# A decoder layer on eight cores: the first chunk of the time mix in plain fp32, tile by tile, and the hand-over from channel mix to attention tile by tile

## The edit

In the first chunk the keys and values are multiplied in plain fp32 (one matmul call for each block, not three), from weights and mixed inputs that aren't split; the weight panels are split later, for the other chunks. Statistics, scales, normalisation and transposes of that chunk go tile by tile; the shift reads the transposed input straight from PSUM with its own table (`before_gain`), and the copy `hT` of that chunk is dropped but for one column. The second chunk's high parts are made ahead of the third's normalisation on ACT, and the loads are reordered. At the end of the channel mix the statistics go by one tile instead of three and one; the context product is put between and behind the transposes; the low part of an attention weight panel, the first quantisation and the addition of the bias come later.

```diff
-    stream = [("w", K), ("w", V), ("m", 0), ("w", KEY0)]
+    stream = [("m", 0), ("w", KEY0)]
...
-    LN_GROUPS = [(0, 3), (3, 4)]
+    LN_GROUPS = [(0, 1), (1, 2), (2, 3), (3, 4)]
...
     def mx_part(c, n):
+        if c == 0:
+            return mx_first[:, n * CH:(n + 1) * CH]
...
             load_x(0)
+            for i, n in enumerate((K, V)):
+                sp.dma_start(w_first[i][:, :, :], source[n]).then_inc(first_in[i], 16)
+            load_x(1)
+            sp.dma_start(real[:, :], t["real"]).then_inc(real_in, 16)
+            load_x(2)
             load_raw(0)
             load_raw(1)
-            load_x(1)
-            sp.dma_start(real[:, :], t["real"]).then_inc(real_in, 16)
-            load_raw(2)
-            load_x(2)
-            load_raw(3)
             sp.dma_start(w_recept[:, :, :], source[R]).then_inc(recept_in, 16)
             load_x(3)
-            load_raw(4)
+            load_raw(2)
...
+            def tm_first_scales():
+
+                for i in range(KT):
+                    pool.wait_ge(first_var, 2 * i + 2)
+                    ins = g.tensor_tensor(sc[:, 2, i:i + 1], sc[:, 4, i:i + 1], half[:, 0:1], ALU.pow)
+                    if i % 2 == 0:
+                        link.mark(ins)
+                        link.settle()
+                        ins = g.tensor_tensor(sc[:, 3, i:i + 1], sc[:, 2, i:i + 1], sc[:, 5, i:i + 1], ALU.mult)
+                    ins.then_inc(first_scale, 1)
...
-            tm_scales(0)
+            tm_first_scales()
             tm_scales(1)
...
             layernorm_scales(0, LN_GROUPS, xa_stats, Chain(pool, xa_scales))
-            quantised(0)
             pool.wait_ge(bo_in, 16)
-            pool.wait_ge(xa_norm_done, TT)
+            pool.wait_ge(xa_lo_done, KT)
             for tt in range(TT):
                 g.tensor_tensor(xt[:, 1 + tt, :], xt[:, 1 + tt, :], bo[:, :], ALU.add).then_inc(bo_done, 1)
+            quantised(0)
...
+            def first_high(i):
+                act.wait_ge(first_in[i], 16)
+                s.activation(w_hi[i][:, :, :], w_first[i][:, :, :], ACT.Copy).then_inc(hi_done, 1)
...
+                if c:
+                    act.wait_ge(scale_done, c)
                 for i, tile in enumerate(TILES[c]):
-                    if c == 0 and i % 2:
-
-                        continue
+                    if c == 0:
+                        if i % 2:
+
+                            continue
+                        act.wait_ge(first_scale, i + 1)
                     if c >= PRE:
                         act.wait_ge(xn_done, tile - FIRST_OWN_TILE + 1)
                     s.activation(xi[:, c % 2, i, :], xi[:, c % 2, i, :], ACT.Identity, bias=sc[:, 3, tile:tile + 1],
...
+            def tm_first_parts():
+
+                act.wait_ge(tables_done, 5)
+                for n in range(2 * KT):
+                    if n < KT:
+                        act.wait_ge(T_done, n + 1)
+                    else:
+
+                        act.wait_ge(mx_done, n - KT + 1)
+                    tm_part(0, n)
...
             tm_normalise(0)
-            weight_high(K)
-            tm_transposed(0)
-            tm_highs(0, 0)
-            weight_high(V)
-            tm_parts(0)
-            tm_highs(0, 1)
-            tm_normalise(1)
+            tm_first_parts()
+            first_high(0)
             mags = iter(range(MAGS_TM))
             for c in range(PRE):
                 if c:
                     tm_highs(c, 1)
                 tm_exponentials(c, 0)
                 tm_exponentials(c, 1)
+                if c == 0:
+                    first_high(1)
+                    tm_normalise(1)
                 tm_transposed(c + 1)
                 tm_parts(c + 1)
-                tm_normalise(c + 2)
+                if c:
+                    tm_normalise(c + 2)
                 tm_exponentials(c, 2)
                 if c == 1:
                     weight_high(KEY0)
                 tm_exponentials(c, 3)
                 tm_highs(c + 1, 0)
+                if c == 0:
+                    tm_normalise(c + 2)
                 magnitudes(next(mags))
...
+            dve.wait_ge(tables_done, 4)
+            v.tensor_tensor(before_gain[:, :, :], rest[:, 0:2, :],
+                            vec[:, LNW:LNW + 1, :].broadcast_to([P, 2, KT]), ALU.mult).then_inc(tables_done, 1)
...
+            def tm_first_statistics(i):
+                dve.wait_ge(x0_in[i], 16)
+                stat.mark(v.bn_stats(st[:, i, :], xi[:, 0, i, :]))
+                stat.settle()
+                stat.mark(v.bn_aggr(mv[:, i, :], st[:, i, :]))
+                stat.settle()
+                v.tensor_scalar(sc[:, 4, i:i + 1], mv[:, i, 1:2], 1.0 + EPS_RMS, EPS_RMS * EPS_LN, ALU.mult,
+                                ALU.add).then_inc(first_var, 1)
+                v.tensor_scalar(sc[:, 5, i:i + 1], mv[:, i, 0:1], -1.0, None, ALU.mult).then_inc(first_var, 1)
+
+            def tm_first_normalise(i):
+                dve.wait_ge(first_scale, i + 1)
+                v.tensor_scalar(xi[:, 0, i, :], xi[:, 0, i, :], mv[:, i, 0:1], sc[:, 2, i:i + 1], ALU.subtract,
+                                ALU.mult).then_inc(first_hp, 1)
...
+            def first_low(i):
+                dve.wait_ge(hi_done, i + 1)
+                v.tensor_tensor(w_lo[i][:, :, :], w_first[i][:, :, :], w_hi[i][:, :, :].bitcast(F32),
+                                ALU.subtract).then_inc(lo_done, 1)
+
+            def tm_first_mix(n):
+
+                i, k = n // KT, n % KT
+                dve.wait_ge(part_done, n + 1)
+                a = mx_part(0, n)[:, 1:CH]
+                v.scalar_tensor_tensor(out=a, in0=tm_pT(0, k)[:, 0:CH - 1], scalar=before_gain[:, i, k:k + 1], in1=a,
+                                       op0=ALU.mult, op1=ALU.add).then_inc(mx_done, 1)
+
+            def tm_first_edge():
+
+                for b, ks in ((0, slice(0, 2)), (6, slice(2, 4))):
+                    v.tensor_tensor(hT[:, ks, 0], ps[:, b:b + 2, CH - 1], vec[:, LNW, ks],
+                                    ALU.mult).then_inc(edge_done, 1)
...
-            tm_statistics(0)
+            dve.wait_ge(setup, 1)
+            tm_first_statistics(0)
+            tm_first_statistics(1)
+            tm_first_statistics(2)
+            tm_first_normalise(1)
+            tm_first_statistics(3)
+            tm_first_normalise(3)
+            dve.wait_ge(tables_done, 5)
+            for n in range(2 * KT):
+                tm_first_mix(n)
+            tm_first_edge()
+            tm_statistics(1)
+            first_low(0)
             tm_fade(0)
-            dve.wait_ge(setup, 2)
-            dve.wait_ge(tables_done, 4)
-
-            dve.wait_ge(scale_done, 1)
-            for i in range(1, KT, 2):
-                v.tensor_scalar(xi[:, 0, i, :], xi[:, 0, i, :], sc[:, 2, i:i + 1], sc[:, 3, i:i + 1], ALU.mult,
-                                ALU.add).then_inc(hp_done, 1)
-            weight_low(K)
-            tm_mix(0, range(KT))
-            tm_lows(0, 0)
-            tm_statistics(1)
-            weight_low(V)
-            tm_mix(0, range(KT, SPLITS[0]))
-            tm_lows(0, 1)
-            dve.wait_ge(real_in, 16)
             tm_fade(1)
             tm_chunk_decay(0)
-            tm_statistics(2)
+            first_low(1)
+            dve.wait_ge(real_in, 16)
             tm_recurrence(0, 0)
             tm_fade(2)
             tm_fade(3)
             tm_chunk_decay(1)
-            tm_mix(1, range(SPLITS[1]))
+            tm_mix(1, range(KT))
+            tm_statistics(2)
+            tm_mix(1, range(KT, SPLITS[1]))
             tm_lows(1, 0)
             for c in range(1, PRE):
                 tm_recurrence(c - 1, 1)
...
-            weight_low(O0)
...
-            quantise_up(0)
-            quantise_clamp(0)
+            dve.wait_ge(xa_norm_done, TT)
+            weight_low(O0)
             for k in range(KT):
                 dve.wait_ge(xa_hi_done, k + 1)
                 v.tensor_tensor(xa_lo[:, k, :], xa_pT[k], xa_hi[:, k, :].bitcast(F32),
                                 ALU.subtract).then_inc(xa_lo_done, 1)
             weight_low(O1)
+            quantise_up(0)
+            quantise_clamp(0)
...
+            def tm_first_transposes():
+
+                for i in range(KT):
+                    pe.wait_ge(*((first_hp, i // 2 + 1) if i % 2 else (hp_done, i // 2 + 1)))
+                    for k in range(KT):
+                        ins = transpose(tm_pT(0, k)[:, i * P:(i + 1) * P], xi[:, 0, i, k * P:(k + 1) * P], ident[:, :])
+                        if i == KT - 1:
+                            ins.then_inc(T_done, 1)
...
+                    if m == 0:
+                        pe.wait_ge(first_in[i], 16)
+                    for k in range(KT):
+                        if m == 0:
+                            pe.wait_ge(mx_done, i * KT + k + 1)
+                        ins = mm(out[:, 0:CH], w_first[i][:, k, cols], mx_part(0, i * KT + k), start=k == 0,
+                                 stop=k == KT - 1)
```

(82 more changed lines are left out.)

## The computation

```python
def reference(x, ctx, ...):                       # x (2, 2048, 512), ctx (2, 128, 384)
    x = x + rwkv(layernorm(x))                    # time mix, then channel mix
    x = x + cross_attention(layernorm(x), ctx)    # 16 heads of 64
    return x + ternary_ffn(layernorm(x))          # 512 -> 2048 -> 512

def rwkv(x):
    h = rmsnorm(x, ln1_w); sh = shift(h)          # sh[t] = h[t - 1]
    xk = h * mix_k + sh * (1 - mix_k)             # the same for xv and xr
    k, v, r = xk @ W_key, xv @ W_value, sigmoid(xr @ W_recept)
    x = x + r * wkv_scan(k, v, -exp(decay), first) @ W_out
    h = rmsnorm(x, ln2_w); sh = shift(h)
    xk, xr = ...                                  # mixed like those above
    return x + sigmoid(xr @ W_recept2) * (relu(xk @ W_key2) ** 2 @ W_value2)
```

## Where the time went without the edit

| | |
|---|---|
| median of 3 runs | 434.52 us (434.14 to 436.93) |
| profiled execution | 434.59 us, span of its slowest core 432.6 us |
| PE / DVE / ACT / POOL busy | 89% / 74% / 56% / 29% |
| granted clock by core | 0.944 to 0.985 |
| PE idle until its first transpose | 14.1 us |
| PE granted clock and busy time, 38 to 52 us | 1.00, 14.00 of 14.00 us |
| DVE busy, 52 to 72 us | 18.75 of 20 us |
| DVE busy, 95 to 140 us | 39.46 of 45 us |
| one ACT copy of a 128x512 part out of PSUM, L766 | 630 ns |
| one DVE shift-and-mix of 128x512, L1084 | 630 ns |
| one DVE low part of a weight panel, L1074 | 2305 ns |

### Its profile

The page is one execution under the profiler, slowest core; times in us unless marked ns, Lnnn a source line. Parts: engine busy times, 40 slices in busy tenths (PEclk is TensorE's granted clock), DMA queues, the critical chain, the costliest instruction groups (busy, mean ns, idle before and its releaser), DMA issues.

```text
span 432.6 us, 5296 instructions; the slowest of 8 cores (425.4 to 432.6 us)
## 1 busy us (share of the span) xinstructions
PE 385.7 (89%) x1868; PEld 285.5 (66%) x1874; DVE 318.6 (74%) x553; ACT 243.7 (56%) x456; POOL 125.5 (29%) x142
## 2 busy tenths in 40 slices
PE   0389998999979999899999999978997789999995
PEld 0367886889969646678888878836784347744542
DVE  4698997986999995894939165475698882768662
ACT  1867986667733413956535075235665982536661
POOL 2153035040112225000040000056498871523110
PEclk9988998999998889998999989999998888999999
DMA  7776180603000850744560998321436562000001
GB/s 184 259 194 176 40 237 25 194 2 97 2 1 0 247 193 0 212 158 142 159 228 12 298 309 297 107 96 58 138 98 198 190 199 93 2 0 2 24 24 48
DMA packets 26728, 53.49 MB, mean 124 GB/s; under 512 B 1232, under 2 KB 1616, under 8 KB 26704
## 3 DMA queue, kind: packets, MB, share of 16 engines
q1 hardware_dynamic: 26704, 53.18, 40.2%
HBM read 52.12 MB, written 1.05 MB: 123 GB/s over the span
## 4 chain that ended last, share of the span: by engine, by line
PE 44%; DVE 18%; POOL 13%; ACT 10%; issue 9%; DMA 4%; SPq 0%; POOLq 0%; DVEq 0%; ACTq 0%
PE ps L1791 7%; PE ps L1721 5%; POOL xa_E L685 5%; PE ps L1905 4%; PE ps L1600 4%; PE ps L1595 3%; PE ps L1596 3%; DVE tm_mx L1084 3%; DMA raw<-in_w_down 3%; PE ps L1645 3%; PE ps L1849 3%; PE ps L1766 3%; PE ps L1725 2%; PE ps L1632 2%; POOL ff_wu L670 2%
## 5 line engine op out<-in xcount | busy, mean ns | idle before, releaser
L1595 PE MATMUL ps<-tm_x_hi,w_hi 128*128 128x512 f32 (+2 forms) x160 | 58.0, 375 | 6.8 <-ACT tm_x_hi L781 4.9
L1596 PE MATMUL ps<-tm_x_hi,w_lo 128*128 128x512 f32 (+2 forms) x160 | 56.7, 366 | 0.0
L1074 DVE TENSOR_TENSOR w_lo<-raw,w_hi 128x2048 fp32r<-128x2048 f32 x15 | 34.6, 2305 | 10.7 <-ACT w_hi L730 10.7
L1600 PE MATMUL ps<-tm_x_lo,w_hi 128*128 128x512 f32 (+2 forms) x160 | 39.6, 370 | 2.6 <-DVE tm_x_lo L1091 2.6
L1595 PEld LDWEIGHTS ps<-tm_x_hi,w_hi 128*128 128x128 f32 x160 | 31.9, 199 | 13.4 <-issue 5.7
L730 ACT ACTIVATE w_hi<-raw 128x2048 fp32r<-128x2048 f32 x15 | 28.6, 1916 | 14.8 <-DMA raw<-in_w_recept 5.5
L1596 PEld LDWEIGHTS ps<-tm_x_hi,w_lo 128*128 128x128 f32 x160 | 32.1, 201 | 4.4
L1600 PEld LDWEIGHTS ps<-tm_x_lo,w_hi 128*128 128x128 f32 x160 | 29.0, 203 | 8.1 <-DVE tm_x_lo L1091 3.1
L806 ACT ACTIVATE raw<-raw 128x2048 f32<-128x2048 f32 x12 | 23.0, 1915 | 15.0 <-DMA raw<-in_w_down 15.0
L1084 DVE SCALAR_TENSOR_TENSOR tm_mx<-tm_hT,rest,tm_mx 128x512 f32<-128x512 f32 (+2 forms) x47 | 27.1, 630 | 4.2 <-ACT tm_mx L766 4.2
L685 POOL TENSOR_TENSOR xa_E<-xa_E,sm 128x512 f32<-128x512 f32 x16 | 25.1, 1579 | 13.9 <-DVE sm L1407 13.9
(11 more groups left out here) (229 smaller groups left out, 989.0 us busy)
## 6 DMA issues: line engine op xcount, KB each, us to landing
raw<-in_w_gate SPq DMA_DIRECT2D x8, 1024.0 KB, 7.4
raw<-in_w_up SPq DMA_DIRECT2D x8, 1024.0 KB, 6.5
raw<-in_w_down SPq DMA_DIRECT2D x8, 1024.0 KB, 7.4
raw<-in_w_key SPq DMA_DIRECT2D x5, 1024.0 KB, 8.8
raw<-in_w_value SPq DMA_DIRECT2D x5, 1024.0 KB, 10.2
tm_xi<-in_x SPq DMA_DIRECT2D x2, 1024.0 KB, 12.0
raw<-in_w_q SPq DMA_DIRECT2D x2, 1024.0 KB, 8.2
raw<-in_w_o SPq DMA_DIRECT2D x2, 1024.0 KB, 6.9
```

What stands on the lines that cost most here:

```text
L1074: v.tensor_tensor(w_lo[n % RING][:, :, :], raw[home[i]][:, :, :], w_hi[n % RING][:, :, :].bitcast(F32), ALU.subtract).then_inc(lo_done, 1)
L1595: mm(out[:, 0:N[c]], w_hi[i][:, k, cols], xh[k], start=k == 0, stop=False)
L1596: mm(out[:, 0:N[c]], w_lo[i][:, k, cols], xh[k], start=False, stop=False)
L1600: ins = mm(out[:, 0:N[c]], w_hi[i][:, k, cols], xl[k], start=False, stop=k == KT - 1)
```

## On the chip

Change in run time: -1.2%.

The changed kernel takes 428.84 us (median of 4 runs, 427.21 to 430.92) where the kernel before takes 434.33 us beside it: a ratio of 0.9879, 95% interval 0.9838 to 0.9919, so 5.5 us less. Some executions run in a slower state, with a lower granted clock on one die: the medians here are of all executions of a kernel, the ratios are worked out from the fast ones alone. The profiled execution has a span of 428.0 us on its slowest core (core 3), where before it was 432.6 us (core 4).

The account below looks back on a forecast made before the run. It held that only chunk 0's preparation delays PE's start, with DVE nearly saturated from 52 us on. Sum: 434.5 - 3.5 (first stretch) - 1.5 (hand-over) = 429.5 us, between 425.5 and 433.5.

Parts of the forecast that it names:

- TensorE's first key matmul at 14.3 us: First chunk, prepared tile by tile without splitting a whole panel: first key matmul near 14.3 us, 6.7 us earlier.
- The 0.63 us taken for one copy and one mix: First chunk: one copy and one mix of 0.63 us each between last transpose, near 13 us, and first key matmul.
- 31 us for the plain fp32 blocks: First chunk's 32 blocks on PE: 1.0 us each in plain fp32, some 31 us, against 22.4 us split.
- Second chunk near 48.5 us: Second chunk's keys on PE: start near 48.5 us, 2 us earlier than before.
- The 2 us allowed for half pace: First chunk on PE: 2 us for matmuls at half pace after the idle start.
- VectorE gains more than TensorE, and 3.5 us survive: First stretch: DVE loses 5 us of low parts, starts the recurrence's second half near 48.5 us; 3.5 us survive.
- Hand-over, 1.5 us: Last value matmul to first query matmul, ahead of attention: 11.9 us becomes 9.8 to 11 us, 1.5 us gained.
- The 2 us of waiting: Ahead of attention: normalising the third tile leaves PE some 2 us idle.

## Afterwards

### Why the prediction was right, and which of its steps were not

The forecast was 429.5 us (425.5 to 433.5); 428.84 us was measured. Its sum was 3.5 us from the first stretch (the preparation and the products of the first chunk) and 1.5 us from the hand-over to attention. The first term held (3.0 us), the second was mis-sized (4.0 us), and the total came out near because the two parts together measured less than their sum. That closeness is in part luck.

**The main cause.** Two parts of about the same size make the gain. The new preparation and plain fp32 of the first chunk alone give 431.13 us beside 434.08 us. The new hand-over from channel mix to attention alone gives 430.1 us beside 434.08 us. In the hand-over three waits of TensorE (2.2, 0.7 and 1.2 us on core 4 before) became one of 2.05 us, with the product of the context between and behind the transposes. In the first part VectorE sets the pace: with 4.90 us of low-part subtractions put back on VectorE, and TensorE's early start kept (keys at 13.9 us, second chunk at 47.9 us), the time was 435.62 us beside 434.12 us, and the value matmuls of the second chunk that wait for the recurrence started at 71.9 us, not 67.8 us. But plain fp32 is not shown to be the whole of that part: the tile-by-tile preparation alone, with the products still split and all low parts still on VectorE, gave 432.0 us beside 434.08 us, 2.1 of the 3.0 us.

**TensorE's first key matmul at 14.3 us: right.** It starts at 14.1 us (20.9 before). Preparing the chunk tile by tile while its products stayed split got only to 19.4 us and to 432.0 us beside 434.08 us, since ScalarE had to wait for the key panel, split it for 1.91 us and make eight copies and a high part first. The 0.63 us taken for one copy and one mix are means over three shapes; those of 128x512 took 0.73 and 0.75 us (medians), too little to matter.

**31 us for the plain fp32 blocks: too much.** I took 1.0 us a block from 12 blocks of the output matmuls, which ran at a mean granted clock of 0.87 on that core (4). At 1.00, 16 blocks took 13.97 us, 0.87 us each, 28 us in all. The row of the stretch that I read (us, then busy us of PE, PE's weight loads, DVE, ACT and GpSimd with their counts, granted clock, DMA share, GB/s):

```profile
147.00:159.00 12.00, 11.54 (x24) 5.16 (x25) 11.90 (x13) 6.05 (x6) 4.18 (x5) 0.87 0.81 276
```

A split block is three matmuls started 0.233 us apart, 0.7 us. The Trainium skill, page "FP8 and Floating Point Precision", section "TensorE Precision Notes", says that true fp32 takes four passes through the array; this trace nearly agrees, 0.87 us to 0.233 us is 3.7 to 1.

**Second chunk near 48.5 us: right by errors that cancel.** It starts at 47.4 us (median of the cores, 50.6 before). The terms as I gave them (14.3, 31, 2 and 2 us) add up to 49.3 us, not 48.5. The blocks at full pace were 3 us cheaper, and a wait that I hadn't seen cost 1.0 to 5.0 us, by core: TensorE stands from about 28 to 31 us on until the second chunk is normalised. The 2 us allowed for half pace were right on five cores, where the first half took 15.6 to 17.0 us and the wait 1.0 to 2.6 us; on the other three it took 13.97 us, and the wait 3.9 to 5.0 us. On all eight the transposes of the second chunk start at 31.6 to 33.1 us, when ScalarE has normalised it, whatever the pace of the first half. The three cores with the long wait pay for it behind it, with 3.4 us at a granted clock of 0.50: their second chunk starts at 48.9 to 49.9 us, that of the other five at 46.8 to 47.6 us. The second chunk's x is only there at 20.35 us (core 3), and then four operations on 4 columns hold GpSimd for 6.79 us while VectorE subtracts a panel, scans twice and subtracts another; with VectorE held back the same four took 1.86 us. By the Trainium skill, page "SBUF — State Buffer", section "SBUF: two separate sides", VectorE and GpSimd share a pair of ports as an exclusive lock, which a VectorE operation with two SBUF inputs keeps from a GpSimd operation that reads SBUF. These two runs agree: beside VectorE, the first of the four ended at 25.47 us, VectorE's first subtraction at 25.41 us, and the last at 30.12 us, the second subtraction at 30.06 us.

**VectorE gains more than TensorE, and 3.5 us survive: right.** VectorE starts the second half of the first chunk's recurrence at 46.1 us (median of the cores), 6.3 us earlier; the forecast was 4.1 us. The value matmuls that wait for the recurrence start 3.4 us earlier, and the first part alone is worth 3.0 us. What the prediction left open is where the other 2.9 us went. Not into the wait at 28 us: with that wait removed (the second chunk's x loaded earlier, and the key panel's low part held back) the second chunk started at 44.5 us, but the waiting values at 68.4 us and the time was 429.78 us beside 434.08 us. It went mostly into ScalarE's order. ScalarE normalised the third chunk (in that run after waiting 6.43 us for its scales, core 6) and ran a magnitude pass ahead of the high parts of the second chunk's values, and VectorE waited 2.38 us for them; in the changed kernel itself it waits 2.38 us at the same place on five cores, and before it didn't wait there on any. With those high parts first, on top of the earlier load, that wait was gone, the waiting values started at 66.0 us and the kernel took 426.59 us beside 434.12 us, a ratio of 0.9833.

**Hand-over, 1.5 us: the mis-sized term.** It measured 4.0 us alone. I summed 5.54 us of context product, 2.2 us of transposes and 2 us of waiting to 9.8 to 11 us, and took the middle. The 2 us of waiting were right (2.05 us on every core). The other two terms were busy times, which overlap: from start to start the context product takes 4.8 us (2.6 and 2.2) and the transposes 1.8 us (1.3 and 0.4), 8.6 us with the wait. From the last value matmul to the first query matmul the traces have 12.1 us before (median of the cores) and 9.0 us with the hand-over alone, 3.1 us less; the queries follow without a gap, since the low parts of the transposed input are ready when the context product ends. In the full change it is 9.0 us on four cores and 10.6 us or a little more on the other four, where TensorE's clock fell behind the wait of 2.05 us: the first half of the context product took 3.14 to 4.44 us, partly at a granted clock of 0.50, where it took 2.74 us at 1.00. The timed gain of 4.0 us is 0.9 us above the traces', less than its own uncertainty of about 1.2 us.

**Not settled.** The two parts alone give ratios of 0.9928 and 0.9904, 0.983 multiplied; together they measured 0.9879 (0.9838 to 0.9919), timed apart from the others. Whether 0.4% is lost between them wasn't tried. Nor were the order of the loads, the later statistics of the third chunk, or ScalarE's order without the earlier load tried by themselves.

### What to carry to other kernels

When TensorE gets its data earlier but the engines that feed it don't get less to do, follow the slower engine's queue to the next wait that ends on it: here 4.9 us of VectorE work moved the ratio from 0.988 to 1.002, while 2.9 us of earlier start for TensorE alone brought nothing. Spending TensorE time (0.87 us a block in plain fp32, not 0.7 us split) takes splitting off ScalarE and VectorE at the head of a program, where TensorE would stand idle; that the trade pays by itself isn't shown here (431.13 us with it, 432.0 us with the tile-by-tile preparation alone, intervals that overlap). Add up steps from start to start, not busy times, and look at the granted clock of the row that a cost is read from: 1.0 us a block at 0.87 was 0.87 us at 1.00. In an in-order queue, put what the critical chain needs ahead of what waits for another engine: moving one group of high parts on ScalarE, in the kernel with the earlier load, took the ratio from 0.991 to 0.983.

### What the runs showed of the hardware

A wait of TensorE can cost more than its length. After 3.70 us of waiting for the recurrence, matmuls started 0.43 us apart at a granted clock of 0.50 (the 1.2 GHz level), where they start 0.23 us apart at 1.00 (2.4 GHz); after a wait of 0.75 us in the changed kernel they stayed at 0.23 us. At these value matmuls of the second chunk, in the traces of all eight kernels and all their cores, the granted clock stayed at 1.00 after all 18 waits of 0.3 to 1.3 us, fell to 0.50 after 14 of 30 waits of 1.9 to 2.3 us, and after all 16 of 3.4 to 3.7 us. Rows of the granted clock in the run with the low parts put back, core 6 (the stretch, then busy us of PE, PE's weight loads, DVE, ACT and GpSimd with their counts, granted clock, DMA share, GB/s):

```profile
60.00:68.00 8.00, 8.00 (x36) 6.43 (x35) 7.10 (x15) 7.26 (x14) 5.15 (x8) 1.00 1.00 305
73.00:78.00 5.00, 5.00 (x12) 3.94 (x13) 2.76 (x3) 5.00 (x9) 0.00 (x0) 0.50 0.01 3
```

There is also a stretch at 0.81 of the full clock in which TensorE doesn't wait: core 4 of the kernel before, TensorE busy for all of it.

```profile
252.00:263.00 11.00, 11.00 (x44) 9.14 (x43) 5.70 (x10) 8.55 (x11) 0.00 (x0) 0.81 1.01 322
263.00:270.00 7.00, 7.00 (x32) 5.80 (x31) 5.94 (x7) 2.53 (x3) 0.00 (x0) 1.00 0.84 283
```

The changed kernel had 1.00 there on the same core, and core 4 in the runs of either part alone had 1.00 from 245 to 270 us. The profiled executions of the kernel before and of the changed kernel had such stretches of 4 to 15 us on all eight cores, before most of all on cores 4 to 7 (mean granted clock 0.944 to 0.954, 0.966 to 0.979 after); the other six profiled executions had none. In the two traces the last value matmul of the channel mix starts 6.3 us earlier after the change, but its first key matmul only 4.1 us earlier. The difference of about 2 us belongs to the clock in that execution and not to the change, which hardly touches that stretch: core by core it took 104.2 us before (median; 101.4 and 101.2 us on cores 0 and 1, which had no such stretch there), 102.0 us after, and 101.7 us in the run of either part alone.
